# Graph layer on one core: one TensorE signal for two summed items, one GpSimd wait for eight free tiles

### What is the reference?

```python
xn = _layernorm(x, axis=-1)
# _L0_gnn_ref(xn, edge_index, W, att_src, att_dst, bias)
xp = (x @ W).reshape(n, H, C)                      # n = 12500, H = 4, C = 64
alpha = leaky_relu(a_src[src] + a_dst[dst], 0.2)
ex = jnp.exp(alpha - amax[dst])
denom = jax.ops.segment_sum(ex, dst, num_segments=n)
msg = xp[src] * (ex / denom[dst])[..., None]
agg = jax.ops.segment_sum(msg, dst, num_segments=n)
out = elu(agg.reshape(n, H * C) + bias)
# _L0_mix_ref: k and v of all nodes, normalized; kv = sum over nodes of k^T v; q @ kv, then a gelu MLP
x = x + out + mix(xn)
x = x + ffn(_layernorm(x))                         # on the top half of the nodes by weight
```

### What does the change do?

TensorE signals after every second item (oe_used), after both tiles of a key/value product (kv_mm), once for two kv_sums (by 2), and once for the two halves of the node MLP where a chunk has both (by 2 x k, so 0 for the first and 2 for the second). Those who wait are adapted: VectorE waits before the even item for both items, GpSimd waits before every eighth tile for the eight tiles to be free and no longer before every fourth.

```diff
-                sp.wait_ge(kv_mm, 2 * q)
+                sp.wait_ge(kv_mm, q)
...
-                    settled(sp, kv_mm, 4 * c + 2 * (NK0 + j) + 2)
+                    settled(sp, kv_mm, 2 * c + (NK0 + j + 1))
...
-                    if wait_free and t % 4 == 0:
-                        pool.wait_ge(oe_used, IC * (c - 2) + t // IT + 2)
+                    if wait_free and t % 8 == 0:
+                        pool.wait_ge(oe_used, IC // 2 * (c - 2) + t // 4 + 2)
...
                 dve.wait_ge(kv_acc, held)
+                dve.wait_ge(kv_mm, q + 1)
                 for t in (0, 1):
-                    dve.wait_ge(kv_mm, 2 * q + t + 1)
...
                 dve.wait_ge(sum_added, IC * c + i + NSB)
-                dve.wait_ge(oe_used, IC * c + i + 1)
+                if i % 2 == 0:
+                    dve.wait_ge(oe_used, IC // 2 * c + i // 2 + 1)
...
                     for k in (0, 1):
                         last = te.matmul(pbank[t][:, :], ...)
-                    last.then_inc(kv_mm, 1)
+                last.then_inc(kv_mm, 1)
...
-            def kv_sums(q, s):
+            def kv_sums(q, s, signal=1):
...
-                last.then_inc(kv_acc, 1)
+                if signal:
+                    last.then_inc(kv_acc, signal)
...
                 for k in range(IT):
                     last = te.matmul(bank[1 + i % NSB][:, 0:ROW], ident[:, :], G[:, s, i * IT + k, :], ...)
-                last.then_inc(oe_used, 1)
+                if i % 2:
+                    last.then_inc(oe_used, 1)
...
-                last.then_inc(m_up, 1)
+                if signal:
+                    last.then_inc(m_up, signal)
...
-                last.then_inc(m_down, 1)
+                if signal:
+                    last.then_inc(m_down, signal)
+
+            def told(mode, k):
+                return 1 if mode == "mix_last" else 2 * k
...
-                    kv_sums(q - 2, 0)
-                    kv_sums(q - 1, 1)
+                    kv_sums(q - 2, 0, 0)
+                    kv_sums(q - 1, 1, 2)
...
-                    mix_up(m, k, c)
+                    mix_up(m, k, c, told(mode, k))
...
-                    mix_down(m, k)
+                    mix_down(m, k, told(mode, k))
```

More of the change, by code:

```diff
@@ L2012, in sum_item, with mix_up @@
                     last = te.matmul(bank[1 + i % NSB][:, 0:ROW], ident[:, :], G[:, s, i * IT + k, :], start=(k == 0), stop=(k == IT - 1))
-                last.then_inc(oe_used, 1)
-            def mix_up(m, k, c):
+                if i % 2:
+                    last.then_inc(oe_used, 1)
+            def mix_up(m, k, c, signal):
                 pe.wait_ge(xtm_in[k], 16 * (c - MIX0) + 16)
@@ L2020, in mix_up, with mix_down @@
                         last = te.matmul(ubank[k][:, f * D:f * D + D], wm[:, i, f * P:f * P + P], xtm[k][:, i, :], start=(i == 0), stop=(i == 1))
-                last.then_inc(m_up, 1)
-            def mix_down(m, k):
+                if signal:
+                    last.then_inc(m_up, signal)
+            def mix_down(m, k, signal):
                 pe.wait_ge(m_act, m + 3)
```

### Where does the old version spend its time?

The page is one execution under the profiler, slowest core; times in us unless marked ns, Lnnn a source line. Parts: engine busy times, 40 slices in busy tenths (PEclk is TensorE's granted clock), DMA queues, the critical chain, the costliest instruction groups (busy, mean ns, idle before and its releaser), DMA issues.

```text
span 4379.5 us, 38810 instructions
## 1 busy us (share of the span) xinstructions
PE 2542.7 (58%) x8271; PEld 1700.3 (39%) x8271; DVE 1935.1 (44%) x4916; ACT 847.6 (19%) x2245; POOL 2098.3 (48%) x2189
## 2 busy tenths in 40 slices
PE   3436155565556556555666555657665663544999
PEld 3324033333333333333444433434443341114888
DVE  6754344444444344444333333333333355775222
ACT  1213211111011111110111110111110105981222
POOL 4444444544544444455554455554445525753343
PEclk6668576677777677666677777676766676776999
DMA  4426422222322322223333333333333325870111
GB/s 146 122 73 164 87 74 79 76 76 75 86 74 75 82 77 74 78 77 97 101 111 102 104 108 106 94 104 104 103 104 108 92 62 166 246 211 20 53 58 47
DMA packets 259970, 426.68 MB, mean 97 GB/s; under 512 B 73682, under 2 KB 165748, under 8 KB 259764
## 3 DMA queue, kind: packets, MB, share of 16 engines
q0 software_dynamic: 96592, 260.07, 22.6%
q1 hardware_dynamic: 163300, 165.80, 12.2%
HBM read 337.21 MB, written 88.48 MB: 97 GB/s over the span
## 4 chain that ended last, share of the span: by engine, by line
issue 32%; PE 30%; another core or an unknown queue 14%; DVE 12%; ACT 6%; SPq 3%; DMA 2%; DVEq 2%; POOL 0%; POOLq 0%; ACTq 0%
PE bank L2012 13%; PE bank L910 4%; PE bank L919 4%; PE bank L1993 3%; PE bank L2030 2%; DVE G L1639 2%; DMA shared<-xnT_d 1%; PE bank L2028 1%; PE bank L1963 1%; ACT L625 1%; ACT G L633 1%; ACT G L635 1%; DVE acc L1655 1%; ACT L619 1%
## 5 line engine op out<-in xcount | busy, mean ns | idle before, releaser
L1226 POOL DMA_INDIRECT G<-tab_d,sidx x1632 | 1543.1, 946 | 1597.8 <-PE bank L2012 918.3
L2012 PE MATMUL bank<-G,ident 128*128 128x264 f32 x3264 | 1174.4, 517 | 1122.2 <-issue 543.0
L2012 PEld LDWEIGHTS bank<-G,ident 128*128 128x128 f32 x3264 | 770.7, 251 | 1524.6 <-issue 967.2
L1655 DVE TENSOR_TENSOR acc<-acc,bank 128x264 f32 x816 | 348.6, 427 | 1216.4 <-remote 845.4
L1639 DVE TENSOR_TENSOR G<-G,bank 128x1024 f32<-128x1024 f32 x408 | 491.2, 1214 | 1.8
L1993 PE MATMUL bank<-kvw,shared 128*128 128x512 f32 x392 | 243.8, 779 | 131.4 <-DMA shared<-xnT_d 104.4
L1881 ACT ACTIVATE bank<-work 128x196 f32<-128x196 f32 x51 | 17.2, 338 | 1447.0 <-DVE work L1626 1447.0
L1963 PE MATMUL bank<-G,acc 128*128 128x264 f32 x392 | 143.6, 528 | 182.2 <-ACT acc L1799 85.4
L1993 PEld LDWEIGHTS bank<-kvw,shared 128*128 128x128 f32 x392 | 99.5, 262 | 248.5 <-issue 238.7
L1556 DVE TENSOR_TENSOR shared<-bank,bkv 128x512 f32<-128x512 f32 x98 | 65.5, 689 | 273.7 <-PE bank L1993 104.3
L1963 PEld LDWEIGHTS bank<-G,acc 128*128 128x128 f32 x392 | 96.9, 259 | 214.9 <-issue 124.6
(11 more groups left out here) (398 smaller groups left out, 3262.0 us busy)
## 6 DMA issues: line engine op xcount, KB each, us to landing
G<-tab_d,sidx POOLq DMA_INDIRECT x1632
acc<-x_in SPq DMA_DIRECT2D x98, 256.0 KB, 2.8
shared<-xnT_d SPq DMA_DIRECT2D x98, 256.0 KB
accP_d<-acc SPq DMA_DIRECT2D x100, 132.0 KB
tab_d<-acc SPq DMA_DIRECT2D x49, 260.0 KB
xnT_d<-acc SPq DMA_DIRECT2D x49, 256.0 KB
mix_d<-acc SPq DMA_DIRECT2D x49, 256.0 KB, 2.1
G<-mix_d SPq DMA_DIRECT2D x49, 256.0 KB
```

Source lines behind the costliest of these rows:

```text
L1226: g.indirect_dma_start(out=G[:, s, t, 0:TR], out_offset=None, in_=tab_d, in_offset=bass.IndirectOffsetOnAxis(ap=sidx[:, s, t:t + 1], axis= ...
L1655: v.tensor_tensor(a, a, bank[1 + i % NSB][:, 0:ROW], ALU.add).then_inc(sum_added, 1)
L2012: last = te.matmul(bank[1 + i % NSB][:, 0:ROW], ident[:, :], G[:, s, i * IT + k, :], start=(k == 0), stop=(k == IT - 1))
```

### How long did it take before?

| | |
|---|---|
| median of 3 runs | 4399.72 us (4389.1 to 4404.38) |
| profiled execution | 4381.32 us, its span 4379.5 us, mean granted clock 0.72 |
| PE busy | 2542.7 us (58%) |
| DVE busy | 1935.1 us (44%) |
| POOL busy | 2098.3 us (48%), 1543.1 us of it the gathers of L1226, x1632 |
| ACT busy | 847.6 us (19%) |
| PE matmuls of L2012 (sums of items) | x3264, 1174.4 us busy, 1122.2 us idle before them |
| DVE adds of L1655 | x816, 348.6 us busy, 1216.4 us idle before them, 845.4 us of it ended by remote |

### Did it help?

Run time went up by 2.2%.

The changed kernel is slower: 4488.5 us median (4466.22 to 4505.47, 9 runs) against 4390.58 us (4382.84 to 4404.38, 10 runs) of the kernel before, ratio 1.0218 with a 95% interval of 1.0194 to 1.0241. The profiled execution has a span of 4506.8 us (before 4379.5), at a mean granted clock of 0.741 (before 0.720): the clock doesn't explain a longer time.

The account below looks back on a forecast made before the run. Bound taken: the TensorE-VectorE exchange over two banks, with late signals, not the gathers. Some 430 us saved on signals against 215 to 320 us of lost overlap, net some 150 us less: 4250 us, range 4020 to 4500 us.

Parts of the forecast that it names:

- the lost overlap: In chunks' early pairs, the even item's add no longer runs under the odd item's matmuls: 215 to 320 us more over 51 chunks.
- the term put at nothing: GpSimd's coarser wait before gathers: transfers start later, but this hides behind the idle time GpSimd has, so no cost.
- half the signals, half the delay: At VectorE's adds, late signals are delivered one after the other, so half as many cost half: some 430 us less.
- the rival named in the prediction: At TensorE's signals, fixed delay, two concurrently: a pair pays one full delay, only overlap lost, about 4650 us; slower: chance 0.3.
- the 1.5 us of the prediction: Upper cost of lost overlap per pair of items, where the clock is low and an item takes 2.12 us.

### Why was the prediction wrong?

The prediction was 4250 us, by two terms: half the signals of TensorE should save half of the time lost to late signals (430 us), and the lost overlap of matmuls and adds should cost 215 to 320 us. GpSimd's coarser wait was put at nothing. The kernel takes 4488.5 us, 2.2% more than before; that this lies within the range of 4020 to 4500 us is no success of the sum, which forecast a gain. As measured, the halved signals saved nothing, the pairs cost 240 us (4248.41 us with the item signals put back), and it was the rest of the change, with the term put at nothing, that saved 2.8%.

**The main cause.** With one signal for two items TensorE has only one signal on its way and stands still until it arrives, in a kernel where GpSimd's gathers delay signals by up to 20 us. Putting the item signals back, with all the rest of the change in place, took the kernel from 1.0218 to 0.972 of the kernel before (4248.41 us). In a key/value chunk of the changed kernel items 12 and 13 are summed at 1507.59 us and their signal comes at 1523.2, when the run of 24 gathers has ended. Both banks are taken until then, so items 14 and 15, 3.89 us of matmuls, begin only at 1523.72, and GpSimd, which needs them before tile 24, resumes at 1528.42. With a signal per item, items 14 and 15 have their own signals, item 15 is summed under the gathers, and GpSimd resumes as soon as the run has ended. Averaged over the 22 key/value chunks, tile 24 is gathered 38.4 us after tile 0 in the changed kernel; it is 34.6 us before the change and also 34.6 us with the item signals back. The key/value product of the next chunk is signalled while the last 8 gathers run, and is held until they are over (1531.38 to 1539.98 us), so the 4 us go straight into the chunk: 68.4 us for 64.0, 97 us in 22 chunks, of 113 us in the loop.

**The step that failed: half the signals, half the delay.** It was read from deliveries 4 to 8 us apart that late signals are delivered one after the other. The trace after shows 82 waits of 9.1 us in place of 161 of 4.7 us in the same window, 747.4 for 754.0 us together. The saving of 430 us didn't come at all. A signal that falls well into the run of gathers is held until the run ends, whether it stands for one item or for two: in the key/value chunks the pair signalled 16 to 18 us after the first gather comes 14 to 17 us late, and with the item signals back item 14 comes 16 us late (median), up to 20. Only at the start of a run do the traces fit a queue: of the signals that VectorE waited for in the key/value chunks, those sent 10 to 12 us after the first gather came 8.9 us late before the change (median of 12) and 3.5 us late after it (median of 22). That gains nothing, for the next signal is held to the end of the run. With three of four gathers left out, and just as many signals, no add waited longer than 1.1 us for TensorE and the kernel took 3129.19 us: that is 1240 us less than with all gathers, for the late signals and whatever else the gathers cost. The two signals of the rows before that looked like a queue were 9.5 and 12.1 us late, side by side (items summed at 2815.54 and 2820.64 us, added at 2825.05 and 2832.78). That comes near the rival named in the prediction, a fixed delay of which two run concurrently, but the delay isn't fixed, and the rival's price of 4650 us was too high.

**The lost overlap was sized about rightly.** Predicted were 3.1 us a pair instead of 2.37, at a low clock up to 1.5 us more. In the last pair of chunks, where nothing is gathered, a pair of the changed kernel takes 2.75 us instead of 2.1, and the whole step 33.0 us instead of 26.2. TensorE's timeline and VectorE's there, in the changed kernel:

```profile
3722.51 3.89 PE L2014 MATMUL bank<-G,ident 128*128 128x264 f32 x8 [0.70 <-DVE acc L1656]
...
3729.84 2.05 PE L2014 MATMUL bank<-G,ident 128*128 128x264 f32 x8 [0.70 <-DVE acc L1656]
3732.59 2.05 PE L2014 MATMUL bank<-G,ident 128*128 128x264 f32 x8 [0.70 <-DVE acc L1656]
...
3732.10 1.00 DVE L1656 TENSOR_TENSOR acc<-acc,bank 128x264 f32 x2 [0.61 <-PE bank L2014]
...
3734.85 1.00 DVE L1656 TENSOR_TENSOR acc<-acc,bank 128x264 f32 x2 [0.61 <-PE bank L2014]
```

TensorE idles 0.70 us in every pair, one add and the two hand-overs (from the end of one engine's work to the start of the other's), and no more where the matmuls are slow (3.89 us), so the 1.5 us of the prediction don't show. Whether this costs anything depends on what else changed. With the pair signal as the only change it is mostly hidden, for what the pairs lose at the start of a chunk is time in which VectorE would otherwise wait for a late signal: the chunks with gathers grew by 0.4 and 0.8 us, and the kernel by 1.3%. Beside GpSimd's coarser wait it isn't hidden: the MLP chunks take 54.4 us with a signal per item and 59.2 with pairs, and 3.6 of these 4.8 us arise between the adds of items 0 and 8 (13.0 us for 9.4), where signals aren't late yet. So of the 233 us by which the loop with item signals is shorter, 114 stand in the MLP chunks and 117 in the key/value chunks (63.1 us for 68.4).

The Trainium skill, "TensorE: Matmul & The Clock Gate", section "The cost: per-tile semaphore tail", says of matmuls packed as tiles of the array that their increments are carried out one by one, at a modelled 26.3 ns each, and that one on the last is enough. Carried over to this kernel, that price would make the 408 item signals saved worth an estimated 11 us. No run here isolates that; what is measured, 0.6 us more for each of the pairs that no gather hides, is over twenty times as much for one signal saved, and of the other sign.

**GpSimd's coarser wait was taken for harmless, and isn't.** Alone it made the kernel 2.4% faster (4265.68 us): the run of gathers starts 2.3 us later in an MLP chunk, more items are through before the signals become late (the first late one is item 10 instead of 8, on average), and the chunk takes 53.9 us for 59.1. In the whole change this gain is lost again: the MLP chunks take 59.2 us. Tile 24 is hardly later there (34.7 us after tile 0, with item signals 34.3); most of the loss is the overlap missing at the start of a chunk. The key/value chunks gain nothing from the coarser wait alone (64.2 us), and with pairs it costs: it asks for all 16 items of a chunk before tile 24, and the last two can't be summed in time. The parts don't add up: alone they measure +1.3%, -2.4% and +0.8% (the last for the coarser key/value and MLP signals), together +2.2%.

**What stays open.** The coarser key/value and MLP signals cost 0.8% alone, nothing beside the wait per eight with a signal per item (0.972 and 0.9757), and 2.5% beside the wait per eight with pairs. So the whole loss isn't that of the pairs: with pairs and the wait per eight alone the kernel took 4365.4 us, 0.9966 of the kernel before. In these two kernels, with and without the coarser key/value and MLP signals, the MLP chunks take 59.2 against 56.7 us, and the key/value chunks 68.4 against 65.5 us. For the key/value chunks the waits of VectorE's bias adds show a part of it, here in the changed kernel and then in the one with pairs and the wait per eight alone:

```profile
L1556 DVE TENSOR_TENSOR shared<-bank,bkv 128x512 f32<-128x512 f32 x98 | 63.1, 687 | 280.0 <-remote 207.2
...
L1556 DVE TENSOR_TENSOR shared<-bank,bkv 128x512 f32<-128x512 f32 x98 | 65.5, 690 | 228.4 <-PE bank L1994 103.7
```

With one signal for both tiles of a product the add begins 9.0 us after the product's end (mean of 22 chunks), 1.9 us after the last gather of the run has been issued; with a signal for each tile it begins 4.4 us after the product's end, 2.8 us before the last gather has been issued. Why the same coarser signals cost nothing in these chunks with a signal per item, and what lengthens the MLP chunks, isn't explained. The pairs with the coarser key/value and MLP signals, but GpSimd's wait of before, were not run, so what the wait per eight does beside them isn't known either. And the traces show that the gathers hold TensorE's signals, but not by which path.

### What carries over to other kernels?

Merging two signals helps only where each signal has a price of its own. Where signals are late for another reason, merging takes away the second one that was on its way meanwhile, and the engine waits out the whole delay with nothing to do. Before merging, look in the timeline how long after the end of the matmuls the waiting engine goes on, and test whether that grows with the number of signals or with what else is running. A change of several parts that share one resource should be run part by part: here one of the parts was worth 2.4% by itself, and the change without its pair signals 2.8%.

### What did the runs show of the hardware?

TensorE's signals to other engines are late while GpSimd gathers without a pause, one gather of 128 rows every 1.25 us. The delay builds up: in the key/value chunks of the changed kernel the pair signalled 10 us after the first gather comes 2 to 4 us late, the one signalled 16 to 18 us after it comes 14 to 17 us late, and that is 2.4 to 4.5 us after the last gather of the run has been issued. GpSimd, which waits for the same semaphore, goes on within a microsecond of VectorE (1496.95 and 1496.28 us with the item signals back), so it is the signal that is late and not the engine that waits. VectorE's signals to TensorE are not late in the same time: in the changed kernel, between two gathers of a run, the first of the two adds from 1503.49 us takes 0.43 us, and TensorE starts on its bank at 1503.97, 0.05 us after its end. The Trainium skill, "DMA: Bandwidth & Descriptors", section "Why a DMA increments its semaphore by 16 and not by 1", says that all 16 DMA engines add 1 to the semaphore for each transfer that GpSimd issues. By it, a run of 24 gathers would bring an estimated 384 increments; whether these are what TensorE's signals compete with, no run here shows.
